# The step from graph attention to the following layers: inverse spread by TensorE, shorter last steps, first graph by halves

**Trace summary.** The page is one execution under the profiler, slowest core; times in us unless marked ns, Lnnn a source line. Parts: engine busy times, 40 slices in busy tenths (PEclk is TensorE's granted clock), DMA queues, the critical chain, the costliest instruction groups (busy, mean ns, idle before and its releaser), DMA issues. The chain is left out here.

```text
span 1010.8 us, 15088 instructions; the slowest of 8 cores (998.8 to 1010.8 us)
## 1 busy us (share of the span) xinstructions
PE 887.7 (88%) x5764; PEld 548.8 (54%) x5764; DVE 809.9 (80%) x1223; ACT 675.3 (67%) x798; POOL 256.7 (25%) x134
## 2 busy tenths in 40 slices
PE   2999994484499999999999999999927999999988
PEld 2798893463144444444444444444414556766777
DVE  4677765698889999999989999999659656768752
ACT  3799991694876888888878888888342443354530
POOL 1111110000333424323332432333210031433320
PEclk9899997555699999999989999999968999999999
DMA  7488832755268878777786876866240002213001
GB/s 228 141 245 256 274 130 111 208 149 167 84 159 230 226 213 233 242 248 235 244 259 214 253 233 229 259 216 217 84 84 35 22 1 61 67 41 105 2 21 63
DMA packets 59512, 163.99 MB, mean 162 GB/s; under 512 B 5296, under 2 KB 28464, under 8 KB 55344
## 3 DMA queue, kind: packets, MB, share of 16 engines
q1 hardware_dynamic: 56848, 158.83, 50.2%
q0 software_dynamic: 2592, 4.20, 2.8%
HBM read 148.13 MB, written 19.07 MB: 165 GB/s over the span
## 5 line engine op out<-in xcount | busy, mean ns | idle before, releaser
L893 PE MATMUL c_p_u<-c_masked,wh 128*128 128x512 f32 x896 | 399.2, 600 | 10.7 <-DVE c_masked L1035 10.5
L893 PEld LDWEIGHTS c_p_u<-c_masked,wh 128*128 128x128 f32 x896 | 169.1, 192 | 214.1 <-issue 199.3
L955 ACT ACTIVATE c_prob<-c_y,exp_bias,bend_sign 128x1024 f32<-128x1024 f32 x128 | 155.6, 1235 | 64.3 <-DVE c_y L1022 49.3
L1035 DVE TENSOR_TENSOR c_masked<-c_prob,adjr 128x1024 f32<-128x1024 f32 x128 | 176.0, 1406 | 7.0 <-PE c_p_u L893 3.6
L850 POOL TENSOR_TENSOR c_acc<-c_acc,c_prob 128x1024 f32<-128x1024 f32 x48 | 117.7, 2453 | 228.4 <-DVE c_acc L850 183.7
L1022 DVE SCALAR_TENSOR_TENSOR c_y<-c_p_e,line_scale,c_y 128x1024 f32<-128x1024 f32 x128 | 157.8, 1272 | 3.6 <-ACT c_y L937 3.6
L937 ACT ACTIVATE c_y<-eb,relu_bias,relu_scale 128x1024 f32<-128x1024 f32 x128 | 153.1, 1233 | 1.1
L282 PE MATMUL a_pw<-a_wt_hi,a_hth 128*128 128x256 f16 x256 | 71.5, 279 | 5.1 <-ACT a_wh L245 2.6
L229 ACT ACTIVATE a_h<-a_xin,a_shift,a_rstd 128x256 f32<-128x256 f32 x128 | 66.1, 598 | 12.0 <-DVE a_shift L179 12.0
L282 PE MATMUL a_pw<-a_wt_lo,a_hth 128*128 128x256 f16 x256 | 71.4, 279 | 0.0
L282 PE MATMUL a_pw<-a_wt_hi,a_htl 128*128 128x256 f16 x256 | 71.4, 279 | 0.0
(11 more groups left out here) (357 smaller groups left out, 1630.6 us busy)
## 6 DMA issues: line engine op xcount, KB each, us to landing
adjr<-in_adj_t SPq DMA_DIRECT2D x128, 512.0 KB, 6.8
a_xin<-in_x SPq DMA_DIRECT2D x16, 1024.0 KB, 9.0
wh_dram<-a_wh SPq DMA_DIRECT2D x16, 1024.0 KB, 9.3
wh<-wh_dram SPq DMA_DIRECT2D x16, 1024.0 KB, 8.2
b_tb<-tau_dram SPq DMA_DIRECT2D x16, 512.0 KB, 5.4
eb<-e_dram SPq DMA_DIRECT2D x16, 512.0 KB, 8.5
c_rinv_all<-z_dram SPq DMA_DIRECT2D x16, 512.0 KB, 5.7
adjr<-in_adj SPq DMA_DIRECT2D x16, 512.0 KB, 3.7
```

The costliest lines, as they stand in the source:

```text
L893: mm = e.matmul(p_u[:, o, half(h)], w, p, start=(t == 0 and n < 2), stop=(t == T - 1 and n >= len(terms) - 2), skip_group_check=True)
L955: e.activation(prob[:, g % PR, :], y[:, g % YR, :], ACT.Exp, bias=shift[:, t, b:b + 1], scale=sg[:, t:t + 1]).then_inc(exp_done, 1)
L1035: e.tensor_tensor(masked[:, g % MR, :], prob[:, g % PR, :], adjr[:, g % ADJ, :], ALU.mult).then_inc(mask_done, 1)
```

**Timings so far.**

- time, median of 3 runs: 1010.02 us (1006.48 to 1059.21)
- the profiled execution: its own time / span of its slowest core: 1012.61 us / 1010.8 us
- spans of the 8 cores: 998.8 to 1010.8 us
- busy: PE, DVE, ACT, POOL: 88%, 80%, 67%, 25%
- layers block (from 745.3 us to the end): about 265 us of the span
- granted clock of TensorE, 750 to 766 us / 806 to 830 us: 0.50 / 1.00

**Reference program.**

```python
def _bn(x, gamma, beta):                      # over all graphs and nodes
    mean = jnp.mean(x, axis=red, keepdims=True)
    var = jnp.mean(jnp.square(x - mean), axis=red, keepdims=True)
    return (x - mean) * jax.lax.rsqrt(var + EPS) * gamma + beta
# layer 0, attention over all 16 graphs
att = jax.nn.softmax(att, axis=2) * adj
h_prime = _bn(jnp.einsum('bij,bjo->bio', att, Wh), g3, b3)
x = x + jax.nn.elu(h_prime)
# layer 1
h = jnp.maximum(_layernorm(x, axis=-1), 0.0)
aggregated = jnp.einsum('bnm,bmd->bnd', adj, h)
t = (1.0 + eps) * h + aggregated
x = x + jax.nn.relu(t @ W1 + b1) @ W2 + b2
# layers 2 and 3: masked attention, and adj @ (h @ weight) + bias, on the same rows
```

**Modification.** For the last graph of attention the inverse is spread to all partitions by eight matmuls with a broadcast column against the identity, into the PSUM that held the logits' common term; ScalarE copies it to SBUF, and the norm reads the product straight from PSUM. The small final steps are reordered, so that those that need the sums alone come ahead of the wait for the squares. In the layers, graph 0's ELU, transposes, row norm and the high part of its aggregation are done by halves of its nodes; its high f16 rows come from a ReLU with f16 output, and the f32 rows are made by a second ReLU. Graph 1's transposes come behind the high aggregation of graph 0, its row statistics ahead of graph 0's low parts, and the splits of three weights behind them; the waits for the weights are split by weight.

```diff
                 e.wait_ge(rinv_done, b + 1)
+                if b == B - 1:
+                    e.wait_ge(y_done, TILES)
+                    for k in range(T):
+                        mm = e.matmul(p_e[:, k * P:(k + 1) * P], rinv[:, k:k + 1].to_broadcast([P, P]), ident[:], start=True, stop=True)
+                    mm.then_inc(last_spread, 1)
+                    return
                 after(e, rows_ready, b)
...
-                if not here(b):
+                if b == B - 1 and o == 0:
+                    e.wait_ge(last_spread, 1)
+                    e.wait_ge(norm_done, KD * b)
+                    e.activation(rinv_all[:], p_e[:], ACT.Copy).then_inc(last_taken, 1)
+                if not 0 <= b < B - 1:
...
+                if b == B - 1:
+                    e.wait_ge(last_taken, 1)
+                    e.wait_ge(square_done, (B - 3) * KD)
+                    e.wait_ge(*((u_first, B) if o == 0 else (pv_done, TILES)))
+                    e.tensor_tensor_reduce(u_of(b)[:, o, :], p_u[:, o, :], rinv_all[:], 1.0, 0.0, ALU.mult, ALU.add,
+                                           sum3[:, o, b - 1:b]).then_inc(norm_done, 1)
...
-            e.wait_ge(square_done, (B - 1) * KD)
             n = [0]
             def link(ins):
...
             e.wait_ge(const_loaded, 16)
             total = 1.0 / (B * N)
             off, mean, spread, ve3, rstd3, moved = (sc3[:, n, :] for n in range(6))
+            scale3, shift3, shift3_up = (keep["norm3"][:, n, :] for n in range(3))
             link(e.tensor_reduce(off, sum3[:], AX, ALU.add))
+            link(e.tensor_scalar(off, off, total, None, ALU.mult))
+            link(e.scalar_tensor_tensor(off, centre, -(B - 1.0) / B, off, ALU.mult, ALU.add))
+            link(e.tensor_tensor(ve3, off, off, ALU.mult))
+            link(e.scalar_tensor_tensor(ve3, variance, 1.0 / B, ve3, ALU.mult, ALU.subtract))
+            link(e.tensor_scalar(ve3, ve3, EPS, None, ALU.add))
+            link(e.tensor_tensor(mean, centre, off, ALU.add))
+            link(e.tensor_scalar(shift3_up, g3b3_sb[:, 1, :], 1.0, None, ALU.add))
+            e.wait_ge(square_done, (B - 1) * KD)
             link(e.tensor_reduce(spread, square3[:], AX, ALU.add))
-            link(e.tensor_scalar(off, off, total, None, ALU.mult))
-            link(e.tensor_scalar(spread, spread, total, EPS, ALU.mult, ALU.add))
-            link(e.scalar_tensor_tensor(off, centre, -(B - 1.0) / B, off, ALU.mult, ALU.add))
-            link(e.scalar_tensor_tensor(spread, variance, 1.0 / B, spread, ALU.mult, ALU.add))
-            link(e.tensor_tensor(mean, off, off, ALU.mult))
-            link(e.tensor_tensor(ve3, spread, mean, ALU.subtract))
-            link(e.tensor_tensor(mean, centre, off, ALU.add))
+            link(e.scalar_tensor_tensor(ve3, spread, total, ve3, ALU.mult, ALU.add))
             assert n[0] == FIN_VAR
             e.wait_ge(fin_pow, 1)
-            scale3, shift3, shift3_up = (keep["norm3"][:, n, :] for n in range(3))
-            link(e.tensor_tensor(scale3, g3b3_sb[:, 0, :], rstd3, ALU.mult))
-            link(e.tensor_tensor(moved, mean, scale3, ALU.mult))
-            link(e.tensor_tensor(shift3, g3b3_sb[:, 1, :], moved, ALU.subtract))
-            e.tensor_scalar(shift3_up, shift3, 1.0, None, ALU.add)
-FIN_VAR = 9
+            e.tensor_tensor(scale3, g3b3_sb[:, 0, :], rstd3, ALU.mult).then_inc(fin, 1)
+            e.wait_ge(fin, FIN_VAR + 1)
+            e.tensor_tensor(moved, mean, scale3, ALU.mult).then_inc(fin, 1)
+            e.wait_ge(fin, FIN_VAR + 2)
+            e.tensor_tensor(shift3, g3b3_sb[:, 1, :], moved, ALU.subtract)
+            e.tensor_tensor(shift3_up, shift3_up, moved, ALU.subtract)
+FIN_VAR = 10
...
-    order = ups(0)
+    order = ups(0) + ups(1)
...
-            rstds(0)
+            for h in range(2):
+                mine = slice(h * T // 2, (h + 1) * T // 2)
+                e.wait_ge(first_var, h + 1)
+                e.tensor_tensor(rstd[:, mine], ve[:, mine], keep["minus_half"][:, mine], ALU.pow).then_inc(first_rstd, 1)
...
+            def first_ups():
+                for g in range(2):
+                    dst = into(("up", 0, g))
+                    for k in range(KD):
+                        e.wait_ge(elu_up, KD * g + k + 1)
+                        for t in range(T // 2):
+                            mm = e.transpose(dst[:, t * D + k * P:t * D + (k + 1) * P], elu[0][:, k, cut(g * T // 2 + t)], ident[:])
+                    mm.then_inc(bank_full, 1)
...
+            def aggregate_first():
+                rows = [into(("agg", 0, d)) for d in range(KD)]
+                for g in range(2):
+                    e.wait_ge(first_hh, g + 1)
+                    for d in range(KD):
+                        for h, half in enumerate(halves):
+                            if g == 0 and d == 0:
+                                e.wait_ge(adjt_loaded[0][h], 16)
+                            for t in range(g * T // 2, (g + 1) * T // 2):
+                                e.matmul(rows[d][:, half], hh[0][:, t, cut(d)], adjt[0][:, t, half], skip_group_check=True,
+                                         start=(t == 0), stop=False)
+                ups(1)
+                e.wait_ge(setup, 4)
+                for d in range(KD):
+                    for t in range(T):
+                        for dia in (diah, dial):
+                            e.matmul(rows[d][:, cut(t)], hh[0][:, t, cut(d)], dia[:], start=False, stop=False, skip_group_check=True)
+                e.wait_ge(hl_ready, ln(1, 0) + 1)
+                for d in range(KD):
+                    for h, half in enumerate(halves):
+                        for t in range(T):
+                            e.matmul(rows[d][:, half], hl[0][:, t, cut(d)], adjt[0][:, t, half], skip_group_check=True,
+                                     start=False, stop=False)
+                    for t in range(T):
+                        mm = e.matmul(rows[d][:, cut(t)], hl[0][:, t, cut(d)], diah[:], start=False, stop=(t % (T // 2) == T // 2 - 1),
+                                      skip_group_check=True)
+                    mm.then_inc(bank_full, 1)
...
-                e.wait_ge(w_lo, 4)
+                e.wait_ge(w_lo, 1)
...
+            def first_exps():
+                for half in (slice(0, N // 2), slice(N // 2, N)):
+                    for k in range(KD):
+                        e.activation(elu[0][:, k, half], own[0][:, k, half], ACT.Exp, bias=norm3[:, 1, k:k + 1],
+                                     scale=norm3[:, 0, k:k + 1]).then_inc(norm_exp, 1)
+            def first_h():
+                for h in range(2):
+                    e.wait_ge(first_shift, h + 1)
+                    for t in range(h * T // 2, (h + 1) * T // 2):
+                        last = e.activation(hh[0][:, t, :], zx[0][:, t, :], ACT.Relu, bias=shift[:, t:t + 1], scale=rstd[:, t:t + 1])
+                    last.then_inc(first_hh, 1)
+                for t in range(T):
+                    e.activation(z[:, t, :], zx[0][:, t, :], ACT.Relu, bias=shift[:, t:t + 1], scale=rstd[:, t:t + 1]).then_inc(h_ready, 1)
...
+            def elu_part(q, k, part, n):
+                e.tensor_scalar(up[q][:, k, part], own[q][:, k, part], norm3[:, 0, k:k + 1], norm3[:, 2, k:k + 1],
+                                ALU.mult, ALU.add).then_inc(norm_up, 1)
+                e.wait_ge(norm_exp, n + 1)
+                e.wait_ge(norm_up, n + 1)
+                e.scalar_tensor_tensor(elu[q][:, k, part], elu[q][:, k, part], 1.0, up[q][:, k, part],
+                                       ALU.min, ALU.max).then_inc(elu_up, 1)
+            def first_half_stats(g):
+                mine = slice(g * T // 2, (g + 1) * T // 2)
+                e.wait_ge(bank_free, free(("up", 0, g)))
+                for t in range(g * T // 2, (g + 1) * T // 2):
+                    e.bn_stats(st[:, t, :], zx[0][:, t, :]).then_inc(ln_stats, 1)
+                e.wait_ge(ln_stats, (g + 1) * T // 2)
+                e.tensor_tensor(sums[:, mine], st[:, mine, 1], st[:, mine, 4], ALU.add).then_inc(first_ends, 1)
+                e.tensor_tensor(small[:, 0, mine], st[:, mine, 1], st[:, mine, 4], ALU.subtract).then_inc(first_ends, 1)
+                e.tensor_tensor(small[:, 1, mine], st[:, mine, 2], st[:, mine, 5], ALU.add).then_inc(first_ends, 1)
+                e.wait_ge(first_ends, g * 5 + 3)
+                e.tensor_tensor(small[:, 2, mine], small[:, 0, mine], small[:, 0, mine], ALU.mult).then_inc(first_ends, 1)
+                e.wait_ge(first_ends, g * 5 + 4)
+                e.scalar_tensor_tensor(small[:, 3, mine], small[:, 2, mine], D / 4.0, small[:, 1, mine], ALU.mult, ALU.add).then_inc(first_ends, 1)
+                e.wait_ge(first_ends, g * 5 + 5)
+                e.tensor_scalar(ve[:, mine], small[:, 3, mine], 1.0 / D, EPS, ALU.mult, ALU.add).then_inc(first_var, 1)
+            def first_shifts(g):
+                mine = slice(g * T // 2, (g + 1) * T // 2)
```

(81 more changed lines are left out.)

**Predicted.** Chains of short steps were taken to bound the stretch from attention's last matmul to TensorE's continuous work in layer 1. Attention's tail 3 plus layers 6.5, about 9.5 us of 1010, gave 1000.5 us, range 995 to 1007.

**Effect.** New time over old: 0.9919, so faster.

The changed kernel takes 998.58 us (median of 6 runs, 997.88 to 1002.86) where the kernel before takes 1008.21 us in the same session. Without the one slow run of before (1059.21 us) the ratio is 0.9919, 95% interval 0.9897 to 0.9942: 8.2 us less (5.8 to 10.4), clear of noise and less than 2%.

What follows compares the result with a forecast made beforehand.

Steps and rivals of the forecast that it cites:

- First aggregation after 12.2 us instead of 18.6: Start of the layers: working by halves cuts ScalarE's first Exp to TensorE's first aggregation from 18.6 to 12.2 us.
- TensorE was to wait between the pieces: Start of the layers: TensorE waits between aggregation pieces, which end about 32 us after the start instead of 38.2.
- MLP product 6 to 7 us earlier: Layers: despite the moved weight splits, the product that started at 796.27 starts 6 to 7 us earlier relative to the stage's start.
- Time saved at this place stays saved: Behind the two changed stretches TensorE is busy 24.00 of 24 us, so time saved there should stay saved.
- Attention's tail: End of attention: spread by TensorE saves some 1.7 us net, fewer linked small steps 1.4, together about 3 us.
- The DRAM trip cost nothing extra: Attention's tail: the trip through DRAM costs nothing extra, as ScalarE's late copy and four queued squares come behind it.
- The other side: Finer pieces idle TensorE into a low clock, plus the weight-split wait: 1013 us; no own chance, over 2% slower 0.02.

**Why the prediction was right in its sum, and where it missed.**

The forecast was 1000.5 us and 9.5 us of gain; measured were 998.58 us and 8.2 us. That the time came out below the forecast with a smaller gain is luck: the forecast counted from 1010.02 us, and the kernel before took 1008.21 beside the changed one. In the profiled executions the end of attention gained 2.3 us where 3 had been put, and the layers 5.3 where 6.5 had been put (here and below medians of the 8 cores, counted from ScalarE's first Exp, with which the layers begin).

The main cause of the gain is the start of the layers. With the layers' code alone changed the kernel took 4.8 us less (ratio 0.9952, 0.9935 to 0.997): TensorE starts the aggregation 12.5 instead of 18.6 us after the first Exp, and the product with the second MLP weight, behind which the rest of the kernel follows in the same order, comes 6.2 us sooner (6.8 in the whole change).

- *First aggregation after 12.2 us instead of 18.6.* Measured 12.5. With the aggregation made to wait for both halves it started after 16.05 us, and the MLP product came 3.6 us later, so 3.5 of the 6.1 us are shown to come from starting on half of the rows; the other 2.5 were not taken apart. This step holds, but for one detail: TensorE was to wait between the pieces, and its 32 products ran for 9.13 us without a gap.
- *MLP product 6 to 7 us earlier, though the weight splits now stand ahead of the hidden layer's low parts.* Measured 6.8. Where they are, the splits cost next to nothing: TensorE waits 1.64 us ahead of the MLP product, and waited 1.47 before. Put back in their old place they cost 4.0 us there on the median core, and 2.3 at the end of the kernel. It is VectorE's program order that decides whether TensorE's earlier start arrives.
- *Time saved at this place stays saved, since TensorE is busy 24 of 24 us behind it.* This is the step that failed: 24 us of work without a gap say nothing of the 181 us behind them. Of 7.0 us saved by the pause ahead of the last layer (from the first Exp to the start of the pause, 228.79 us before and 221.83 after) 5.3 reached the end. About 1.0 went to TensorE's clock behind that pause and 0.8 to the last store. The pause is the same in both kernels: 3.67 us without a matmul, while ScalarE and VectorE make the next rows and their low parts; from its end to the last matmul before took 28.81 us and after 29.83.

The chain of waits (start us, us, what) of before on core 1, then of after on core 3, at this place:

```profile
972.50 4.79 DVE d_hl L1667
977.29 0.14 issue
977.43 1.05 PE d_bank L1401 x16
978.48 8.65 PE d_bank L1352 x64
```

```profile
956.26 4.79 DVE d_hl L1771
961.05 0.14 issue
961.19 1.87 PE d_bank L1436 x16
963.05 8.76 PE d_bank L1377 x64
```

The same 16 transposes take 1.87 instead of 1.05 us: they run at the low clock. The 20 us around the pause have a granted clock of 0.83 on all eight cores after and on one of eight before, of 0.91 on the other seven. Neither part of the change owns this. With the attention's code alone changed four cores show 0.83, with the layers' code alone three.

The loss follows the clock of each core. Over one profiled execution each of the kernel before, the changed one and six variants of them, 28 of 64 cores show 0.83 there and take 29.8 to 30.1 us behind the pause, 31 show 0.91 and take 28.5 to 28.9, five show 1.00 and take 27.3. With the layers' code as before 11 of 32 cores show 0.83, with the new one 17 of 32, and the means are 28.97 and 29.33 us. So of the 1.0 us some 0.4 is left on average over four executions of each kind, and the rest is as far as these traces go the luck of one execution; why a core gets one clock or the other is open. The 0.8 us of the last store are no luck: they show on every core of every kernel with the new layers (last section).

- *Attention's tail: 1.7 us from the spread by TensorE and the norm from PSUM, 1.4 from the reordered small steps.* Mechanism right, size of the first too large. The small steps gave what was said: with them alone the stretch from the last attention matmul to the first Exp fell from 9.81 to 8.42 us, 1.39 less. With the spread too the stretch fell to 5.80, 2.6 us more instead of the 3.3 of two squares and a copy, as the chain is now TensorE, norm, square and steps with no queue left in it. The spread costs TensorE 1.7 us ahead of the end of its last product (14.03 us from the matmuls of the softmax sums instead of 12.36), where 1.5 had been put. Net 0.95 us.
- *The DRAM trip cost nothing extra.* Right: with the trip kept and only the two squares of the graph before moved ahead of the copies, the stretch fell to 7.94 us by itself. That is 1.87 us for no extra work, twice what the spread and the norm from PSUM, which moves the same two squares, bring net. By these numbers both reorderings without the spread would give 9.81 - 1.39 - 1.87 = 6.55 us with 12.36 ahead of it, 0.9 us less than the change's 5.80 with 14.03; an estimate, not run.
- *The other side, that finer pieces leave TensorE idle for a low clock.* It did not come at the start of the layers: from 12 to 20 us behind the first Exp the clock was 0.71 after (core 3) and 0.50 before (core 1). A low clock did cost time elsewhere: behind the pause ahead of the last layer, as above, and, with the weight splits put back, behind a pause of TensorE of 3.03 us, where the clock was 0.80 over 8.5 us.

One reading of the rows was narrow: the forecast let the aggregation of before end 38.2 us behind the first Exp, which was that of core 1. The median core had 39.3, as its clock rose later: 21.4 us behind the first Exp on core 1, 24.5 on core 4. The Trainium skill ("TensorE: Matmul & The Clock Gate", section "What's actually happening") says that one kernel runs a different number of its matmuls at the low clock from run to run, with the phase of the clock gate at its start. The trace shows the like between the eight cores of one execution, which end this aggregation between 38.2 and 39.7 us in one and the same program.

The price of the small steps can be estimated, too. The Trainium skill ("VectorE: DVE Perf Modes", the section on the TRN2 errata) has a tensor_tensor of N f32 elements at (N + 151) / 0.96 ns, checked there at 512 and 2048 elements. For N = 2 that is an estimate of 0.16 us; the trace agrees, with 0.16 us for 128x2 steps and 0.20 from one start to the next.

**What to carry to other kernels.**

Before a transfer is replaced at a serial tail, read what released the waiting instruction: here it was ScalarE's own order, and moving two squares in it was worth 1.87 us, where taking the DRAM trip out, with the same two squares moved, was worth 0.95 net. Where two stages meet, halves of the data let the next stage's TensorE work begin early, but the gain arrives only if the engine that finishes that work (here VectorE) is cleared of deferrable splits in the same change. And count a stage's gain at the end of the kernel, not at its own end, and over several executions: the same pause of 3.67 us further on was followed by 27.3 to 30.1 us of the same work, by the clock that a core had there.

**What the runs showed that was not expected.**

The last store, 512 KB of the output, lands later when the layers' code is the changed one. From the end of the last addition on VectorE to the end of the span are 3.21 to 3.48 us on the 32 cores of the four kernels with the layers as before, and 3.82 to 4.31 on the 32 of the four with the new ones (medians 3.22 before, 4.07 after). The DMA view of the last 6 us of core 1 before, then of core 3 after (the line of GB/s has 40 slices):

```profile
GB/s 0 0 0 0 0 0 0 0 0 0 0 0 0 0 0 0 0 0 0 0 0 0 0 0 27 287 389 382 389 382 382 389 389 369 109 0 0 0 0 0
DMA packets 528, 0.52 MB, mean 87 GB/s; under 512 B 16, under 2 KB 528, under 8 KB 528
```

```profile
GB/s 0 0 0 0 0 0 0 0 0 0 0 0 0 0 0 0 0 164 341 430 362 362 362 369 362 375 239 41 20 20 27 27 20 27 0 0 0 0 0 0
DMA packets 529, 0.53 MB, mean 89 GB/s; under 512 B 16, under 2 KB 528, under 8 KB 528
...
q14 instruction: 1, 0.01, 0.8%
```

After has one packet more, an instruction load of 0.01 MB, and a tail of 20 to 27 GB/s behind the store: about the rate of a single one of the 16 engines (some 380 GB/s together, so an estimate of 24 each), late by about a microsecond. The packet is there, 1.2 to 1.7 us behind the last addition, on all 32 cores with the new layers and on none of the 32 with the old ones. That it delays one engine's share of the store is read from this and was not isolated: the kernels with the packet differ from the others in the whole code of the layers.

And the clock, with the weight splits put back: ahead of the first product with the first MLP weight TensorE paused 2.37, 2.61 and 2.67 us on three cores of one execution, whose clock stayed 1.00 behind it, and 2.78 to 3.10 us on the other five, whose clock fell for a while (0.80 over 8.5 us on core 1). The product with the second weight came 1.4 us later on these five. No such order holds at the pause ahead of the last layer, where five of 64 cores kept 1.00 behind 3.67 us.
